# Order of work at a stage seam: first logits spread around the next batch's logits, and kernel 3's exponentials ahead of kernel 1's

## What was changed

In the first stage's last four steps TensorE made both pairs of first logits one after the other, behind the column sums, and VectorE took both maxima behind the normalization. Now TensorE makes the first pair ahead of the column sums, then the first half of the next batch's logits, the second pair, the second half, and the mixing products as before after those. VectorE takes the first pair's maxima ahead of the column maximum and the normalization, the second pair's in the old place. At the entry, kernel 3's logits of all 16 heads come first, each group of four heads in two banks; then groups of kernel 3's values alternate with groups of kernel 1's logits, which are written to the banks that kernel 3's exponentials have left (`FIRST1` gives group and bank). ScalarE runs kernel 3's four exponentials, kernel 1's first, the copy of the value product, and kernel 1's other three. Later readers of those banks wait for kernel 1's exponentials. The transfers for batch 1 still wait for `st_ps`, which now counts kernel 1's logits.

```diff
...
+                    def first_maxima(b, i):
+
+                        if TAIL <= b < NB:
+                            n = (b - TAIL) * 2 + i
+                            out = bank(1, 2)
+                            dve.wait_ge(first_ps, n + 1)
+                            dve.tensor_reduce(nmaxn[:, 0, 2 * n:2 * n + 2], out[:, :, 0:L], axis=AX.X, op=ALU.max, negate=True)
+                            dve.tensor_reduce(nmaxn[:, :, 2 * n:2 * n + 2].rearrange("p c j -> p j c")[:, :, 1:3],
+                                              out[:, :, L:2 * L].rearrange("p j (c n) -> p j c n", c=2),
+                                              axis=AX.X, op=ALU.max, negate=True).then_inc(first_done, 1)
...
+                        first_maxima(b, 0)
                         if has(b - 1):
 
                             dve.wait_ge(col_ps, b)
...
-                        if TAIL <= b < NB:
-
-                            for n in range((b - TAIL) * 2, (b - TAIL) * 2 + 2):
-                                out = bank(1, 2)
-                                dve.wait_ge(first_ps, n + 1)
-                                dve.tensor_reduce(nmaxn[:, 0, 2 * n:2 * n + 2], out[:, :, 0:L], axis=AX.X, op=ALU.max, negate=True)
-                                dve.tensor_reduce(nmaxn[:, :, 2 * n:2 * n + 2].rearrange("p c j -> p j c")[:, :, 1:3],
-                                                  out[:, :, L:2 * L].rearrange("p j (c n) -> p j c n", c=2),
-                                                  axis=AX.X, op=ALU.max, negate=True).then_inc(first_done, 1)
+                        first_maxima(b, 1)
...
+                        if TAIL <= b < NB:
+                            first_logits((b - TAIL) * 2)
                         if has(b - 1):
 
                             pe.wait_ge(rinv_done, b)
...
+                        logits(b + 1, 0)
                         if TAIL <= b < NB:
-                            for n in range((b - TAIL) * 2, (b - TAIL) * 2 + 2):
-                                first_logits(n)
-                        logits(b + 1, 0)
+                            first_logits((b - TAIL) * 2 + 1)
                         logits(b + 1, 1)
                         if b in (TAIL - 1, TAIL):
                             mixing_weights(b - TAIL + 1)
...
+            FIRST1 = ((0, 2), (1, 4), (3, 6), (2, 2))
+
+            def four(p, g):
+
+                return p[:, g * J:(g + 1) * J, :].rearrange("p (a j) l -> p a (j l)", a=2)
...
                     def first():
                         for g in range(G):
-                            exponentials3(0, g, J * (g % 2))
-                            exponentials1(0, 0, g, J * (g % 2))
-                        copy_y3T(0)
+                            act.wait_ge(t3_ps, g + 1)
+                            act.activation(four(p3, g), bank(2 * g, 2), ACT.Exp, scale=2.0).then_inc(e3_done, 1)
+                        for n, (g, base) in enumerate(FIRST1):
+                            act.wait_ge(st_ps, n + 1)
+                            act.activation(four(p1[0], g), bank(base, 2), ACT.Exp, scale=2.0).then_inc(e1_done, 1)
+                            if n == 0:
+                                copy_y3T(0)
...
+                        if b == 1 and g == 0:
+                            pe.wait_ge(e1_done, G)
...
+                    def first_transposed3(g):
+
+                        for j in range(J):
+                            head = g * J + j
+                            for i in range(NT):
+                                last = pe.matmul(bank(2 * g + j // 2)[:, (j % 2) * L + i * P:(j % 2) * L + (i + 1) * P],
+                                                 kstk[0:FULL, head, i * P:(i + 1) * P], qlstk[0:FULL, head, :],
+                                                 start=True, stop=True)
+                        last.then_inc(t3_ps, 1)
+
+                    def first_transposed1(g, base):
+
+                        for j in range(J):
+                            head = g * J + j
+                            last = pe.matmul(bank(base + j // 2)[:, (j % 2) * L:(j % 2 + 1) * L], klstk[0:FULL, head, :],
+                                             qstk[0:FULL, head, :], start=True, stop=True)
+                        last.then_inc(st_ps, 1)
+
+                    def values_group(b, g):
+
+                        va = vall[:, b, :].rearrange("p (t h w) -> p t h w", t=NT, w=VW)
+                        for i in range(NT):
+                            for j in range(J):
+                                last = pe.matmul(bank(0)[SLOT * j:SLOT * j + VW, g * M:(g + 1) * M],
+                                                 va[:, i, g * J + j, :], p3[:, g * J + j, i * P:(i + 1) * P],
+                                                 start=i == 0, stop=i == NT - 1)
+                        return last
+
                     def kernel3_values(b):
-                        va = vall[:, b, :].rearrange("p (t h w) -> p t h w", t=NT, w=VW)
-                        pe.wait_ge(exp_done, (b + 1) * (2 * G))
+
+                        pe.wait_ge(exp_done, b * (2 * G))
                         for g in range(G):
-                            for i in range(NT):
-                                for j in range(J):
-                                    last = pe.matmul(bank(0)[SLOT * j:SLOT * j + VW, g * M:(g + 1) * M],
-                                                     va[:, i, g * J + j, :], p3[:, g * J + j, i * P:(i + 1) * P],
-                                                     start=i == 0, stop=i == NT - 1)
+                            last = values_group(b, g)
                         last.then_inc(y3T_ps, 1)
 
                     def values_to_landmarks(b):
...
+                        if b == 0:
+                            pe.wait_ge(e1_done, G)
...
                     def first():
+                        pe.wait_ge(shift_loaded, 16 * 3)
+                        pe.wait_ge(nrow_done, 1)
                         for g in range(G):
-                            transposed_logits(0, g, False, J * (g % 2))
-                        kernel3_values(0)
+                            first_transposed3(g)
+                        pe.wait_ge(e3_done, 1)
+                        values_group(0, 0)
+                        for n in range(1, G):
+                            pe.wait_ge(e3_done, n + 1)
+                            first_transposed1(*FIRST1[n - 1])
+                            last = values_group(0, n)
+                        last.then_inc(y3T_ps, 1)
+                        pe.wait_ge(e1_done, 1)
+                        first_transposed1(*FIRST1[3])
                         values_to_landmarks(0)
...
                                 if half_ == 1 or past:
                                     pe.wait_ge(sq_act, turn(b, half_) - NU + a + 1)
+                                elif a % 2 == 0:
+                                    pe.wait_ge(e1_done, 2 + a // 2)
...
```

More of the change, by code:

```diff
@@ L880, in build @@
                      "cu_dve", "thin_done", "x_ps", "xT_done", "xo_ps", "out_step",
-                     "h_done", "clear", "zT_ps", "zT_done", "z_ps", "ya_done", "repeated")
+                     "h_done", "clear", "zT_ps", "zT_done", "z_ps", "ya_done", "repeated",
+                     "t3_ps", "e3_done", "e1_done")
             (stk_loaded, k2_loaded, s_ps, nmax_done, st_ps, exp_done, y3T_ps, y3T_done, yn_ps, yn_step, yn_done, kk_ps, e0_done, sq_ps,
              sq_act, sq_dve, cu_ps, cu_act, cu_dve, thin_done, x_ps, xT_done, xo_ps,
-             out_step, h_done, clear, zT_ps, zT_done, z_ps, ya_done, repeated) = (sem("ny_" + n) for n in names)
+             out_step, h_done, clear, zT_ps, zT_done, z_ps, ya_done, repeated,
+             t3_ps, e3_done, e1_done) = (sem("ny_" + n) for n in names)
             LAST = ITERS - 1
@@ L971, in _, with exponentials3, exponentials1 @@
                 def _(act):
-                    def exponentials3(b, g, base=0):
+                    def exponentials3(b, g):
                         act.wait_ge(st_ps, b * G + g + 1)
-                        act.activation(p3[:, g * J:(g + 1) * J, :], bank(base, 4)[:, :, 0:L], ACT.Exp, scale=2.0).then_inc(exp_done, 1)
-                    def exponentials1(b, x, g, base=0):
+                        act.activation(p3[:, g * J:(g + 1) * J, :], bank(0, 4)[:, :, 0:L], ACT.Exp, scale=2.0).then_inc(exp_done, 1)
+                    def exponentials1(b, x, g):
                         if b == 1 and g == 0:
@@ L979, in exponentials1 @@
                             act.wait_ge(k2_stored[2], 16 * (NB // EXPS))
-                        act.activation(p1[x][:, g * J:(g + 1) * J, :], bank(base, 4)[:, :, L:2 * L], ACT.Exp,
+                        act.activation(p1[x][:, g * J:(g + 1) * J, :], bank(0, 4)[:, :, L:2 * L], ACT.Exp,
                                        scale=2.0).then_inc(exp_done, 1)
@@ L1127, in logits, with transposed_logits @@
                         last.then_inc(s_ps, 1)
```

(9 more changed lines are left out.)

## What the kernel has to compute

```python
Q_lm = Q.reshape(b, h, 128, seg, d).mean(axis=-2)
K_lm = K.reshape(b, h, 128, seg, d).mean(axis=-2)
kernel_1 = softmax(einsum('bhld,bhmd->bhlm', Q, K_lm))
kernel_2 = softmax(einsum('bhmd,bhnd->bhmn', Q_lm, K_lm))
kernel_3 = softmax(einsum('bhmd,bhld->bhml', Q_lm, K))
X = matmul(matmul(kernel_1, _iterative_inv(kernel_2)), matmul(kernel_3, V))
```

## Baseline

| | |
|---|---|
| median of 3 runs | 1847.3 us (1846.58 to 1850.87) |
| profiled execution, its own time | 1842.0 us |
| span of the profile | 1840.2 us |
| TensorE busy | 1635.8 us (89%) |
| VectorE busy | 1256.8 us (68%) |
| ScalarE busy | 1089.5 us (59%) |
| mean granted TensorE clock | 0.955 |

### One profiled run, no edit

How to read it: one execution, slowest core, us unless ns; L and a number is a source line. 1 busy time by engine, 2 the same in 40 slices (tenths; PEclk the granted TensorE clock), 3 DMA queues, 4 the chain that set the end, 5 groups by cost and what they waited for, 6 DMA issues and landing times. The chain is left out here.

```text
span 1840.2 us, 41543 instructions
## 1 busy us (share of the span) xinstructions
PE 1635.8 (89%) x15606; PEld 1456.7 (79%) x15606; DVE 1256.8 (68%) x3683; ACT 1089.5 (59%) x2728; POOL 524.3 (28%) x1048
## 2 busy tenths in 40 slices
PE   6767766999999999999999999999957988988986
PEld 6656655999999999999999999999846777777764
DVE  4468865776677677667757766776655877877864
ACT  2478864756766675676667576666713544544543
POOL 1468851223222222322222222323210111111110
PEclk9888987999999999999999999999977999999999
DMA  5579876123303312330331233030023343343340
GB/s 155 140 209 256 242 224 185 35 61 93 82 14 93 94 35 61 93 88 8 92 94 29 67 92 71 26 76 3 1 69 121 104 141 111 117 151 118 122 138 19
DMA packets 100543, 180.96 MB, mean 98 GB/s; under 512 B 16109, under 2 KB 78829, under 8 KB 92493
## 3 DMA queue, kind: packets, MB, share of 16 engines
q1 hardware_dynamic: 99910, 176.73, 34.3%
q10 hardware_dynamic: 432, 1.57, 0.2%
HBM read 111.01 MB, written 78.25 MB: 103 GB/s over the span
## 5 line engine op out<-in xcount | busy, mean ns | idle before, releaser
L965 POOL TENSOR_TENSOR ya<-ey,e 128x32 f32<-128x32 f32 x768 | 284.8, 382 | 751.8 <-ACT e L1002 747.0
L1222 PE MATMUL ps<-ey 128*128 128x144 f32 x3072 | 414.9, 288 | 3.0 <-DVE ey L1096 2.7
L1222 PEld LDWEIGHTS ps<-ey 128*128 128x128 f32 x3072 | 387.4, 190 | 13.7 <-DVE ey L1096 13.0
L1002 ACT ACTIVATE e<-ps 128x288 f32<-128x288 f32 x768 | 296.9, 419 | 143.1 <-PE ps L1222 110.0
L1246 PE MATMUL ps<-gu,e 128*128 128x144 f32 x2560 | 346.5, 289 | 0.4 <-DVE gu L1084 0.4
L1246 PEld LDWEIGHTS ps<-gu,e 128*128 128x128 f32 x2560 | 322.6, 190 | 10.0 <-issue 9.3
L1015 ACT ACTIVATE ey<-ps 128x288 f32<-128x288 f32 x640 | 248.7, 411 | 99.2 <-PE ps L1246 69.2
L1084 DVE SCALAR_TENSOR_TENSOR gu<-ey,e 128x256 f32<-128x256 f32 x640 | 270.0, 422 | 0.0
L1096 DVE SCALAR_TENSOR_TENSOR ey<-ey,ya 128x32 f32<-128x32 f32 x640 | 115.2, 189 | 190.2 <-ACT ey L1015 172.3
L1081 DVE SCALAR_TENSOR_TENSOR gu<-e,ey 128x32 f32<-128x32 f32 x768 | 158.9, 211 | 81.0 <-ACT e L1002 76.7
L1533 PE MATMUL ps<-mask,identb 128*128 128x256 bf16 x512 | 144.8, 283 | 41.3 <-DVE nmax L1438 15.1
(11 more groups left out here) (182 smaller groups left out, 2972.3 us busy)
## 6 DMA issues: line engine op xcount, KB each, us to landing
k_scratch<-expo SPq DMA_DIRECT2D x16, 1024.0 KB, 4.7
k2n<-k_scratch SPq DMA_DIRECT2D x16, 1024.0 KB, 11.4
qstk<-tok_parts SPq DMA_DIRECT2D x16, 768.0 KB, 5.4
kstk<-tok_parts SPq DMA_DIRECT2D x16, 768.0 KB, 8.2
tok_parts<-partsb SPq DMA_DIRECT2D x32, 384.0 KB, 2.6
tok_parts<-partsb SPq DMA_DIRECT2D x32, 256.0 KB, 2.9
tok_parts<-tok_parts SPq DMA_DIRECT2D x28, 256.0 KB, 6.9
tok_parts<-partsa SPq DMA_DIRECT2D x18, 384.0 KB, 2.9
```

The source lines that it names most:

```text
L965: pool.tensor_tensor(ya[:, a], ey[:, a, :, P:EW], e2[:, a, :, P:EW], ALU.add).then_inc(ya_done, 1)
L1002: act.activation(e2[:, a], prod(a)[:, :, 0:EW], ACT.Copy).then_inc(sq_act, 1)
L1222: last = pe.matmul(prod(a)[:, i, 0:EW], ey[:, a, i, 0:P], ey[:, a, i, :], start=True, stop=True)
```

## On the chip

The kernel needs nearly the same time, 0.42% less.

| | before | changed |
|---|---|---|
| median | 1849.45 us (12 runs, 1846.23 to 1854.26) | 1843.07 us (12 runs, 1837.85 to 1846.53) |
| ratio to before, 95% interval | | 0.9958 (0.9945 to 0.9972) |
| profiled execution | 1842.0 us | 1840.83 us |

The change makes the kernel 0.42% faster. The ratio is 7.8 us of 1849.45; its interval runs from 5.2 to 10.2 us. The two profiled executions differ by only 1.2 us in all: single executions scatter by several microseconds, and the profiled one of the kernel before (1842.0 us) was quicker than all its 12 timed runs.

What follows compares the result with a forecast made beforehand. The prediction took both places as chains of steps waiting for one another, with nothing covering a gain or loss. About 7 us (first stage) plus 4 us (entry) made 11, shaded to 10: 1837.3 us, range 1833 to 1843.

Steps and rivals of the forecast that it cites:

- The first stage, forecast 7 us: First stage's last four steps: first pair's maxima taken while VectorE idles, second pair's logits under the normalization; about 7 us less.
- The split over the steps: First stage's last four steps: gains of 0.8, 3, 2.3 and 0.8 us, summed to about 7 us.
- The entry up to the value product: Landmark entry: TensorE becomes the chain, 9.6 us instead of 13.2 us, 3.7 us less even at the low clock.
- I count 4 us: Landmark entry: 3.7 us, 1 to 2 us more from clock, some lost to later loads; 4 us, kept by later steps.
- the 11 us that the prediction added up: Whole kernel: about 7 us from the first stage plus 4 us from the landmark entry, before shading to 10.
- The discount for transfers: Whole kernel: the 11 us sum shaded to 10 for transfers that don't come forward with the work.
- The strongest way to the other side: Landmark loads late, batch 1's stacks holding its logits: some 6 us lost, nothing gained, 1853 us; slower given 0.03.

## Review

### Why the prediction was right, and which step missed

**The outcome.** The kernel was forecast at 1837.3 us, 10 us below the 1847.3 us of its first three runs, and faster by over 0.3%. It measured 0.9958 of before (0.9945 to 0.9972), a gain of 7.8 us. The base moved too: over 12 runs the kernel before has a median of 1849.45 us, and the changed one, at 1843.07 us, is at the upper end of the forecast's 1833 to 1843. The main cause is the first stage: with its part alone the kernel took 1843.81 us, ratio 0.9967, and with the landmark entry's part alone 1850.36 us, ratio 0.9997. The prediction had the right direction for the right main reason, and was too high by about what it gave to the entry.

**The first stage, forecast 7 us: right in sum.** The trace shows 7.7 us less from the row maxima before step 12's exponentials to the entry's first logit (52.83 to 45.13); with this part alone it was 7.5 us in the trace and 6.1 us in the timing (3.7 to 8.7). The mechanism is as described: VectorE was idle while the exponentials ran and then had two pairs of maxima and the normalization to do, with TensorE's second pair waiting in between. In step 13 the delay from the last exponential to the next row maxima fell from 4.79 to 0.87 us. The split over the steps was less good. From one step's exponentials to the next it was 2.0, 3.4, 1.4 and 0.9 us, against 0.8, 3, 2.3 and 0.8 forecast; that the first was too small and the third too large is luck for the sum. Almost all of the gain in the trace is VectorE's order: with that alone, and TensorE's instructions in their old order, the first stage's stretch was 7.3 us shorter, though the kernel's time fell by only 3.7 us (1.1 to 6.1). When the first pair's banks come free early, TensorE writes the second pair ahead of the normalization by itself.

**The entry up to the value product, forecast 9.6 instead of 13.2 us: right.** The values ended 8.5 us after the first logit instead of 13.2, and the inverse's first products came after 10.70 us instead of 15.41, 4.7 us earlier. The forecast's difference at the low clock is 3.6 us (the prediction's 3.7 is a slip of 0.1), and the other 1.1 us come from the granted clock, for which it allowed 1 to 2 us: it was 0.93 over the last 3.6 us of values and kernel 1's logits, most of that at 2.4 GHz, where the old values began at 0.50 (1.2 GHz) and had 0.53 over all. The Trainium skill, "TensorE: Matmul & The Clock Gate", Part 1, says that the array runs at 1.2 GHz until work has been sustained. The traces agree as far as they go: in all three with the new order TensorE worked without a gap from the entry's first logit and the clock rose during the values, and in all three with the old order, which has short gaps in the logits and one of 2.03 us before the values, it was 0.50 to 0.54 in the values. That the gaps are the reason was not tested by themselves.

**"I count 4 us", kept by the landmark steps: this step failed.** The prediction saw that batch 1's loads are released later and let them take "some" back. They took all of it. In the kernel before, the last of the four klstk loads was issued at 307.4 and took about 7.9 us, so it landed at about 315.3, and batch 1's logits, which need it, began at 318.4: a slack of 3.1 us. The change brings the logits 4.7 us forward and releases the loads 1.4 us later (9.1 instead of 7.7 us after the first logit, as they wait for the last of kernel 1's logits; the prediction said about 2); klstk also landed 0.7 us slower (8.6 us). 4.7 + 1.4 + 0.7 - 3.1 = 3.7 us, and the trace shows TensorE waiting 3.67 us for klstk. Behind this wait the granted clock is 0.66 and 0.61 until the squares of the inverse's third round: from batch 1's first logits to those it took 4.58 us instead of 2.90, 1.7 us more. The Trainium skill, "TensorE: Matmul & The Clock Gate", Part 1 (on oscillation) describes this pattern, a matmul kernel that falls to the low clock through its waits for DMA; here the trace agrees, though the first 0.5 us of matmuls behind the wait still ran at the upper level. The sum from the entry's first logit: 4.7 us ahead at the inverse's first products, 3.8 lost by batch 1's logits (3.67 of them the wait), 1.7 lost behind them, and so 0.8 us behind at the third squares.

**That the load is the cause was tested, not only read.** With the full change and only kstk and qlstk of batch 1 loaded as soon as kernel 3's logits had been read, the wait fell to 0.3 us, the clock stayed at 1.00, the third squares came 5.7 us sooner, and the kernel took 1837.65 us, ratio 0.9937. That is 11.6 us below before by the ratio, about the 11 us that the prediction added up ahead of its discount. So its sum fits a kernel with the loads split, which the change doesn't make, and that this kernel's time is so near 1837.3 us says nothing for the forecast of the changed one.

**The discount for transfers** ("shaded to 10"), 1 us, was meant for transfers that don't come forward with the work. In the first stage the trace shows a little of it: step 14's exponentials waited for the store of an old buffer until 262.78, 0.5 us longer than for their maxima, and the next logits 0.53 us for landmark loads. The large part was batch 1's loads. The strongest way to the other side in the prediction had these two, late landmark loads and batch 1's stacks holding its logits, at some 6 us lost with nothing gained: the second happened, at 3.7 us of wait and 1.7 us of clock, but the first stage's gain stood beside it.

### What to carry to other kernels

When an engine idles while another fills, and then has several independent jobs, do first the job whose buffer a third engine is waiting for; here one moved pair of reductions per step gave 7.3 of 7.7 us in the trace, and 3.7 us (1.1 to 6.1) in the kernel's time. When a chain is shortened, look for the next transfer that the chain's end releases, and compare its slack (landing to first use) with the gain plus any later release: what exceeds the slack is lost, and the idle wait can cost the clock as well. If one semaphore releases several loads, ask which of them could go when an earlier read is done.

### What the runs showed of the hardware

The low clock can last past the entry in one execution and not in another with the same instructions there. (In the lines below the eighth column is again the granted clock.) With the first stage's part of the change alone the value products took 3.61 us, and the windows behind them show:

```profile
303.60:306.10 2.50, 1.12 (x4) 0.72 (x4) 0.68 (x2) 0.58 (x1) 0.00 (x0) 0.50 0.99 241
306.10:310.20 4.10, 4.04 (x17) 4.04 (x18) 1.94 (x7) 0.00 (x0) 0.00 (x0) 0.50 1.07 239
```

With VectorE's order alone, whose entry is the same as before, the values took 3.51 us, and then:

```profile
303.50:306.00 2.50, 0.98 (x6) 0.74 (x7) 0.68 (x2) 0.60 (x1) 0.00 (x0) 1.00 0.96 241
306.00:310.00 4.00, 4.00 (x35) 4.00 (x34) 3.42 (x14) 1.33 (x4) 0.63 (x3) 1.00 1.07 245
```

The inverse's first 16 products took 4.21 us in the one and 2.23 us in the other, and batch 1's logits came 26.69 and 23.29 us after the first logit. That is 3.4 us by the clock, as much as an experiment here was to tell. Whether it is chance isn't shown: there is one trace of each, and the two kernels differ in TensorE's order in the first stage. The execution with the low clock took 1849.14 us, the longest of its kernel's 11 runs, whose median is 1843.81, so such an entry may be a part of the scatter of 8 to 10 us between a kernel's runs. It is a reason not to compare single profiled executions by their ends.
